# Graph attention layer: the residual added by DVE from PSUM, and statistics of two rows in one instruction

**Profile.** How to read it: one execution, slowest core, us unless ns; L and a number is a source line. 1 busy time by engine, 2 the same in 40 slices (tenths; PEclk the granted TensorE clock), 3 DMA queues, 4 the chain that set the end, 5 groups by cost and what they waited for, 6 DMA issues and landing times.

```text
span 742.5 us, 22145 instructions
## 1 busy us (share of the span) xinstructions
PE 659.2 (89%) x5575; PEld 584.2 (79%) x5575; DVE 598.1 (81%) x2578; ACT 580.8 (78%) x1676; POOL 493.4 (66%) x521
## 2 busy tenths in 40 slices
PE   1026988999999989999989999989999999999986
PEld 1015977988987878888978898877988988888854
DVE  3134667989988978999988989778999999989793
ACT  0015987998888978999969999877999999889632
POOL 3577777777777777777777777765777777772000
PEclk9999997999998998999999999989999999999998
DMA  1445777587776877777767778757777887786233
GB/s 32 67 115 136 175 166 170 121 187 184 179 184 159 186 181 163 177 177 180 177 160 181 179 184 188 183 134 163 190 184 181 185 192 183 175 187 163 71 89 77
DMA packets 211713, 118.14 MB, mean 159 GB/s; under 512 B 86619, under 2 KB 203388, under 8 KB 211568
## 3 DMA queue, kind: packets, MB, share of 16 engines
q1 hardware_dynamic: 194672, 82.96, 45.7%
q0 software_dynamic: 16896, 33.58, 21.4%
HBM read 89.68 MB, written 26.76 MB: 157 GB/s over the span
## 4 chain that ended last, share of the span: by engine, by line
PE 48%; SPq 19%; DMA 11%; issue 8%; DVE 8%; ACT 3%; POOL 2%; ACTq 0%; DVEq 0%; POOLq 0%
PE p_out L1214 10%; PE p_out L1217 9%; PE p_h L1234 9%; SPq L649 7%; PE p_att L1257 6%; PE p_src L1265 4%; DMA xs<-in_x_dram,idx 4%; PE p_att L1252 3%; SPq L646 3%; PE p_node L1270 3%; DMA xn<-in_x_dram 2%; SPq L636 2%; PE p_h L1240 2%; SPq L708 2%; SPq L655 2%
## 5 line engine op out<-in xcount | busy, mean ns | idle before, releaser
L748 POOL DMA_INDIRECT xs<-in_x_dram,idx x500 | 477.7, 955 | 163.8 <-issue 144.7
L1126 ACT ACTIVATE rs<-xs,negmean 128x128 f32<-128x128 f32 x500 | 160.7, 401 | 109.2 <-DVE negmean L879 104.0
L1217 PEld LDWEIGHTS p_out<-v,mask 128*100 128x100 f32 x944 | 121.5, 172 | 65.0 <-issue 64.4
L865 DVE BATCH_NORM_STATS2 moments<-xs 128x6 f32<-128x128 f32 x500 | 133.6, 282 | 43.6 <-DMA xs<-in_x_dram,idx 32.5
L1130 ACT ACTIVATE rn<-xn,negmean 100x128 f32<-100x128 f32 x500 | 158.9, 396 | 0.0
L1234 PE MATMUL p_h<-w_h,rsT 128*128 128x132 f32 x1000 | 143.6, 290 | 9.6 <-ACT efT L1163 9.6
L869 DVE BATCH_NORM_STATS2 moments<-xn 100x6 f32<-100x128 f32 x500 | 121.5, 277 | 35.0 <-DMA xn<-in_x_dram 34.5
L1234 PEld LDWEIGHTS p_h<-w_h,rsT 128*128 128x128 f32 x1000 | 130.9, 202 | 10.2 <-issue 10.2
L1214 PE MATMUL p_out<-xn,ident 100*100 100x512 f32 x236 | 132.0, 642 | 4.7 <-ACT o L1149 4.6
L1217 PE MATMUL p_out<-v,mask 128*100 128x128 f32 x944 | 127.3, 279 | 0.0
L1257 PE MATMUL p_att<-w_tgt,rnT 128*100 128x4 f32 x1000 | 108.3, 231 | 0.0
(11 more groups left out here) (122 smaller groups left out, 756.7 us busy)
## 6 DMA issues: line engine op xcount, KB each, us to landing
xn<-in_x_dram SPq DMA_DIRECT2D x125, 200.0 KB
out_dram<-o SPq DMA_DIRECT2D x125, 200.0 KB
ef<-in_edge_attr_dram SPq DMA_DIRECT2D x500, 32.0 KB
rel_row<-relative_node_scratch SPq DMA_DIRECT2D x125, 100.0 KB
xs<-in_x_dram,idx POOLq DMA_INDIRECT x500
same_as_before_scratch<-hs SPq DMA_DIRECT2D x4, 252.0 KB
flags<-same_as_before_scratch SPq DMA_DIRECT2D x25, 40.3 KB
hs<-in_dst_dram SPq DMA_DIRECT2D x1, 195.3 KB
```

The lines of the kernel that those rows point to most:

```text
L748: gp.indirect_dma_start(out=xs[:, s.at % GB, i, :], out_offset=None, in_=x, in_offset=bass.IndirectOffsetOnAxis(ap=idx[:, b, u:u + 1], axis=0)
L865: nc.vector.bn_stats(flat[:, u, 0, :], xs[:, s.at % GB, i, :]).then_inc(stats_raw, 1)
L1126: last = nc.scalar.activation(rs[:, s.at % SHORT, i, :], xs[:, s.at % GB, i, :], ACT.Relu, scale=2.0, bias=negmean2[:, s.at % SHORT, i, 0:1])
L1217: last = nc.tensor.matmul(sums_bank[0:NT, i, :], mask[:, s.at % SHORT, i, :], v[:, s.at % SHORT, i, :], start=False, stop=i == GU - 1)
```

**Timings so far.**

| what | value |
|---|---|
| median of three runs | 739.81 us (736.03 to 743.42) |
| the profiled execution's own time | 744.2 us |
| span of the profile | 742.5 us |
| PE busy | 659.2 us (89%) |
| DVE busy | 598.1 us (81%) |
| ACT busy | 580.8 us (78%) |
| GpSimd busy | 493.4 us (66%) |
| L1214, matmul of identity and xn (x236) | 132.0 us |
| L1149, ACT's copy of o (x118) | 67.8 us |
| L865, statistics of xs (x500) | 133.6 us |
| L869, statistics of xn (x500) | 121.5 us |
| GpSimd waiting for ACT's rs | 12.5 us |
| DVE waiting for loads of xn, of xs | 34.5 us, 32.5 us |

**Task.**

```python
h = jnp.maximum(_layernorm(x, axis=-1), 0.0)
hh = (h @ W_node.T).reshape(N, H, HD)           # H = 4, HD = 32
e = (edge_attr_64 @ W_edge.T).reshape(E, H, HD)
att = jnp.sum(jnp.concatenate([hh[src], hh[dst], e], -1) * a, -1)
att = jnp.where(att > 0, att, 0.2 * att)
m = jnp.maximum(segment_max(att, dst), 0.0)
ex = jnp.exp(att - m[dst])
denom = segment_sum(ex, dst) + (E - deg)[:, None] * jnp.exp(-m)
w = ex / denom[dst]
out = x + segment_sum(w[:, :, None] * hh[src], dst).reshape(N, 128)
```

**Patch.**

- The residual is no longer a matmul. PE's four matmuls of the sums write the bank with start and stop of their own, and DVE adds xn to the bank and writes o, right behind the means of its step. ACT's copy of o is gone.
- One statistics instruction reads two rows interleaved, so that the sums of even and odd elements which it keeps apart are those of the two rows. There are four instead of eight a step. ReLU's bias is then the mean itself without a scale of 2, and the variance needs no combination of two halves: two operations a batch instead of six.
- Two small operations stand behind each statistics instruction in place of one.
- The load that overwrites xn waits for the output instead of the sum.

```diff
 def load_nodes(s):
-    wait(sp, sums_done, s.value(1, 1 - LONG))
+    wait(sp, out_ready, s.value(1, 1 - LONG))

 def statistics(s, small_part):
-    for i, u in enumerate(range(us.start, us.stop)):
-        nc.vector.bn_stats(flat[:, u, 0, :], xs[:, s.at % GB, i, :]).then_inc(stats_raw, 1)
-        small_part(i)
+    for i in range(0, GU, 2):
+        u = us.start + i
+        nc.vector.bn_stats(flat[:, u // 2, 0, :],
+                           xs[:, s.at % GB, i:i + 2, :].rearrange("p u d -> p d u")).then_inc(stats_raw, 1)
+        small_part(i)
+        small_part(i + 1)
...

 def means(s):
-    nc.vector.scalar_tensor_tensor(negmean2[...], half[:, :, :, 0, 1], -1.0, half[:, :, :, 1, 1], ALU.mult, ALU.subtract)
+    nc.vector.tensor_scalar(negmean[...], pairs, -1.0, None, ALU.mult)

+def outputs(s):
+    b, us = place(s)
+    dve.wait_ge(sums_done, s.value(1, 1))
+    wait(dve, out_stored[s.at % GB], s.turns(GB, 16))
+    nc.vector.tensor_tensor(o[:, s.at % GB, :, :], bank_of_sums(s)[0][0:NT, :, :], xn[:, b, us, :],
+                            ALU.add).then_inc(out_ready, 1)

 def variances(s, n):
     if n == 0:
-        nc.vector.tensor_tensor(r4, half[:, :, :, 0, 1], half[:, :, :, 1, 1], ALU.subtract)
-        nc.vector.tensor_tensor(var4, half[:, :, :, 0, 2], half[:, :, :, 1, 2], ALU.add)
+        nc.vector.tensor_scalar(var, moments[:, b, :, :, :, 2], 1.0 / D, EPS, ALU.mult, ALU.add)
     elif n == 1:
-        nc.vector.tensor_tensor(r4, r4, r4, ALU.mult)
-        nc.vector.tensor_scalar(var4, var4, 4.0 / D, 4.0 * EPS, ALU.mult, ALU.add)
-    elif n == 2:
-        nc.vector.tensor_tensor(var4, var4, r4, ALU.add)
-    elif n == 3:
         nc.vector.tensor_scalar(rstd.bitcast(i32), ...)

 DVE, step(t, at):
     means(t)
...
+    if within(t + -COPIED):
+        outputs(t + -COPIED)
     small_part(2 * GU)
     masks(t + -WEIGHED)

 ACT, relu_rows(s):
-    nc.scalar.activation(rs[...], xs[...], ACT.Relu, scale=2.0, bias=negmean2[...])
+    nc.scalar.activation(rs[...], xs[...], ACT.Relu, bias=negmean[...])
 ACT, step(t, at):
-    act.wait_ge(sums_done, s.value(1, 1))
-    wait(act, out_stored[s.at % GB], s.turns(GB, 16))
-    nc.scalar.copy(o[:, s.at % GB, :, :], bank_of_sums(s)[0][0:NT, :, :]).then_inc(out_ready, 1)

 PE, sums(s):
-    pe.wait_ge(node_loaded[s.at % LONG], s.turns(LONG, 16, 16))
-    nc.tensor.matmul(sums_bank[0:NT, :, :], ident[0:NT, 0:NT], xn[:, b, us, :], start=True, stop=False)
     pe.wait_ge(v_ready, s.value(1, 1))
     for i in range(GU):
         last = nc.tensor.matmul(sums_bank[0:NT, i, :], mask[...], v[...],
-                                start=False, stop=i == GU - 1)
+                                start=True, stop=True)
```

More of the change, by code:

```diff
@@ L461, in gat_layer @@
         maskT = sb("maskT", [NT, BR, BU, P], bf16)
-        moments = sb("moments", [P, BR, BU, 2, 2, 3])
+        moments = sb("moments", [P, BR, BU // 2, 2, 2, 3])
         rstd = sb("rstd", [P, BR, BU, 2])
@@ L497, in gat_layer @@
         efT = sb("efT", [P, SHORT, 2, P])
-        negmean2 = sb("negmean2", [P, SHORT, GU, 2])
+        negmean = sb("negmean", [P, SHORT, GU // 2, 2, 2])
         rs = sb("rs", [P, SHORT, GU, D])
@@ L503, in gat_layer @@
         v = sb("v", [P, SHORT, GU, D])
-        var4 = sb("var4", [P, BU, 2])
-        r4 = sb("r4", [P, BU, 2])
+        var = sb("var", [P, BU, 2])
+        root = sb("root", [P, BU, 2])
         tgt = sb("tgt", [NT, BU, H])
@@ L577, in gat_layer @@
         gathers_begun = sem("gathers_begun")
-        idx_ready, var4_ready, guess_ready, rstd_steps = sem("idx_ready"), sem("var4_ready"), sem("guess_ready"), sem("rstd_steps")
+        idx_ready, var_ready, guess_ready, rstd_steps = sem("idx_ready"), sem("var_ready"), sem("guess_ready"), sem("rstd_steps")
         tgt_steps, tgt3_ready, z3_done = sem("tgt_steps"), sem("tgt3_ready"), sem("z3_done")
@@ L766, in _ @@
             nc.vector.tensor_copy(pivot[:, :], dst_a[:, :].rearrange("p (c e) -> p c e", c=BC)[:, :, BL - 1]).then_inc(pivots_cast, 1)
-            nc.vector.memset(moments[:, :, :, :, :, :].rearrange("p b u a c m -> p (b u a c m)"), 0.0)
+            nc.vector.memset(moments[:, :, :, :, :, :].rearrange("p b q a u m -> p (b q a u m)"), 0.0)
             nc.vector.memset(headmask[:, :], 0.0).then_inc(pre, 1)
@@ L862, in statistics @@
                 dve.wait_ge(src_gathered[s.at % GB], s.turns(GB, 16 * GU, 16 * GU))
-                flat = moments[:, b, :, :, :, :].rearrange("p u a c m -> p u a (c m)")
-                for i, u in enumerate(range(us.start, us.stop)):
-                    nc.vector.bn_stats(flat[:, u, 0, :], xs[:, s.at % GB, i, :]).then_inc(stats_raw, 1)
+                flat = moments[:, b, :, :, :, :].rearrange("p q a u m -> p q a (u m)")
+                for i in range(0, GU, 2):
+                    u = us.start + i
+                    nc.vector.bn_stats(flat[:, u // 2, 0, :],
+                                       xs[:, s.at % GB, i:i + 2, :].rearrange("p u d -> p d u")).then_inc(stats_raw, 1)
                     small_part(i)
+                    small_part(i + 1)
                 dve.wait_ge(node_loaded[s.at % LONG], s.turns(LONG, 16, 16))
-                for i, u in enumerate(range(us.start, us.stop)):
-                    nc.vector.bn_stats(flat[0:NT, u, 1, :], xn[:, b, u, :]).then_inc(stats_raw, 1)
+                for i in range(0, GU, 2):
+                    u = us.start + i
+                    nc.vector.bn_stats(flat[0:NT, u // 2, 1, :],
+                                       xn[:, b, u:u + 2, :].rearrange("n u d -> n d u")).then_inc(stats_raw, 1)
                     small_part(GU + i)
+                    small_part(GU + i + 1)
             def means(s):
                 b, us = place(s)
-                half = moments[:, b, us, :, :, :]
+                pairs = moments[:, b, us.start // 2:us.stop // 2, :, :, 1]
                 wait(dve, node_relu, s.value(1, 1 - SHORT))
-                dve.wait_ge(stats_raw, s.value(2 * GU, 2 * GU))
-                nc.vector.scalar_tensor_tensor(negmean2[:, s.at % SHORT, :, :], half[:, :, :, 0, 1], -1.0, half[:, :, :, 1, 1],
-                                               ALU.mult, ALU.subtract).then_inc(means_ready, 1)
+                dve.wait_ge(stats_raw, s.value(GU, GU))
+                nc.vector.tensor_scalar(negmean[:, s.at % SHORT, :, :, :], pairs, -1.0, None, ALU.mult).then_inc(means_ready, 1)
             def masks(s):
@@ L915, in variances @@
                 b, _ = batch_of(s)
-                half = moments[:, b, :, :, :, :]
-                k = lambda n: s.turns(GB, 4 + 3 * NEWTON, n)
                 if n == 0:
                     dve.wait_ge(means_ready, s.turns(GB, GB, GB))
-                    nc.vector.tensor_tensor(r4[:, :, :], half[:, :, :, 0, 1], half[:, :, :, 1, 1], ALU.subtract).then_inc(rstd_steps, 1)
-                    nc.vector.tensor_tensor(var4[:, :, :], half[:, :, :, 0, 2], half[:, :, :, 1, 2], ALU.add).then_inc(rstd_steps, 1)
+                    nc.vector.tensor_scalar(var[:, :, :].rearrange("p (q u) a -> p q a u", u=2), moments[:, b, :, :, :, 2], 1.0 / D, EPS, ALU.mult, ALU.add).then_inc(var_ready, 1)
                 elif n == 1:
-                    dve.wait_ge(rstd_steps, k(2))
-                    nc.vector.tensor_tensor(r4[:, :, :], r4[:, :, :], r4[:, :, :], ALU.mult).then_inc(rstd_steps, 1)
-                    nc.vector.tensor_scalar(var4[:, :, :], var4[:, :, :], 4.0 / D, 4.0 * EPS, ALU.mult, ALU.add).then_inc(rstd_steps, 1)
-                elif n == 2:
-                    dve.wait_ge(rstd_steps, k(4))
-                    nc.vector.tensor_tensor(var4[:, :, :], var4[:, :, :], r4[:, :, :], ALU.add).then_inc(var4_ready, 1)
-                elif n == 3:
-                    dve.wait_ge(var4_ready, s.turns(GB, 1, 1))
-                    nc.vector.tensor_scalar(rstd[:, b, :, :].bitcast(i32), var4[:, :, :].bitcast(i32), -0.5, float(0x5F3759DF),
+                    dve.wait_ge(var_ready, s.turns(GB, 1, 1))
+                    nc.vector.tensor_scalar(rstd[:, b, :, :].bitcast(i32), var[:, :, :].bitcast(i32), -0.5, float(0x5F3759DF),
                                             ALU.mult, ALU.add).then_inc(guess_ready, 1)
@@ L940, in inverse_deviations @@
                 elif n <= 3 * NEWTON:
-                    dve.wait_ge(rstd_steps, s.turns(GB, 4 + 3 * NEWTON, 4 + n))
+                    dve.wait_ge(rstd_steps, s.turns(GB, 3 * NEWTON, n))
                 if n < 3 * NEWTON and n % 3 == 0:
-                    nc.vector.tensor_tensor(r4[:, :, :], r, r, ALU.mult).then_inc(rstd_steps, 1)
+                    nc.vector.tensor_tensor(root[:, :, :], r, r, ALU.mult).then_inc(rstd_steps, 1)
                 elif n < 3 * NEWTON and n % 3 == 1:
-                    nc.vector.scalar_tensor_tensor(r4[:, :, :], r4[:, :, :], -0.5, var4[:, :, :], ALU.mult, ALU.mult).then_inc(rstd_steps, 1)
```

(12 more changed lines are left out.)

**Predicted.** Three engines run almost abreast in the bulk; DVE was to pass GpSimd and become the limit. From 740 us, +16 for DVE's pace, -10 for stalls and -3 for the drain gave 743 us, range 726 to 757.

**After the run.** Slower: a run takes 2.5% more time than it did.

The changed kernel takes 756.15 us (median of four runs, 755.29 to 763.53) against 738.27 us before, measured with it: ratio 1.0254, 95% interval 1.0168 to 1.0341. It is slower by about 18 us. The two profiled executions are only 11 us apart (755.33 and 744.2 us), because that of the kernel before lay 6 us above its median; this matters for every comparison of the two traces.

The account below looks back on a forecast made before the run.

Parts of the forecast that it names:

- slower by over 1%: Outcome class of the whole forecast, chance 0.32; beside it, faster by over 1% had 0.25 and within 1% 0.43.
- DVE's pace: In the bulk, DVE rises to 5.1 us a step, passing GpSimd by about 0.15 us over some 110 steps: +16 us.
- The statistics: On DVE, eight cost 1.6 us and four 1.4, gain spent on dependent small operations; shorter variances give back 0.7 us a batch.
- 10 us of stalls that PE's slack would remove: In the bulk, PE loses 1.1 us of work a step, and its slack removes stalls: about -10 us.
- The drain: At the kernel's end, PE's part shrinks and DVE's grows; the last 22.5 us go by PE's sums: -3 us.
- The theory of the experiments: In the follow-up runs: DVE's time alone sets the new pace, and PE's relief is worth nothing in time.

**Why the prediction was wrong.**

**The forecast.** It was 743 us, about no change, between 726 and 757, for a kernel that takes 756.15 us: inside the range, 1 us under its upper end, but the sum came out 13 us short, and the measured slowing by 2.5% (1.7 to 3.4%) was given a chance of 0.32 as "slower by over 1%".

**Main cause, foreseen but outweighed in the sum.** The addition makes DVE the slowest engine. With nothing but a spare addition of 667 ns a step put on DVE, which no engine waits for, the kernel before went from 738.1 to 755.68 us, as much as the whole loss. The residual moved to DVE without the new statistics took 766.14 us, 10 us more than that, and the new statistics bring it to 756.15: 17.6 for DVE's time, 10 more that the move brings beside its relief of PE and ACT (DVE's waits for PE's sums are 5 us of it), 10 back from the statistics. With three quarters of the addition taken out of the changed kernel and the rest left alone it took 742.23 us.

**DVE's pace: right.** The prediction put DVE at 5.1 us a step against GpSimd's 5.0 and the cost at 16 us. A batch of five steps takes 25.65 us in the steady stretch of the trace (607.53 to 633.18), 5.13 us a step; over the 109 steps of the bulk that is 14 us. (Two readings behind it were a little off: the batch of 24.1 us that the pace before was read from holds another wait of 0.20 us, and PE's 4.8 us a step is that of a batch at the full clock; over the bulk PE was busy for 5.07 us a step.)

**The statistics: right in the main.** Four instructions in place of eight were forecast to give DVE little beside the shorter variances, 0.7 us a batch in all. Alone they left the time where it was (737.98 against 738.1 us). Their rows fell by 51 us of busy time, the engine's busy time only by 15 us, and beside the addition they shorten DVE's median batch, waits taken off, from 26.15 to 25.79 us. In a row of independent statistics the next one starts about 0.2 us behind a short one of 282 ns and 0.33 us behind a long one of 422 ns, so the rows count overlaps twice; and where two dependent small operations now stand together the second waits for the end of the first, starting 0.21 us behind it in place of 0.10 to 0.13 us for an independent one. The Trainium skill, Perfetto Trace Analysis, Optimizing Scalar/DVE Operations, says that about half of a DVE instruction's fixed cost in the profile overlaps with the next instruction. The trace agrees roughly: 128 elements more cost 140 ns, which leaves 142 ns fixed (an estimate), and some 80 of them overlap (282 ns in the row, 0.2 us apart). The Trainium skill, VectorE: DVE Perf Modes, Rules for kernel authors, advises to lower the number of chained operations rather than their semaphores. Here the waits show beside the number: four operations fewer in the variances and half as many statistics took only 0.6 us of DVE's busy time off a batch, as more of the small operations then stood at a wait; the pairs of rows show this, no run isolates it.

**The step that failed: 10 us of stalls that PE's slack would remove.** The prediction took 10 us off for stalls in the bulk that PE's free time would end. Nothing of it came. In an execution of 738 us with the old residual the 109 steps of the bulk take 560.2 us, 15 more than at 5.0 us each; in the changed kernel they take 574.5 us, again 15 more than at 5.13 us each. With 0 in place of the 10, 14 for the pace and 3 for the drain the sum is 738 + 14 + 3 = 755 us.

Two things were wrong in the term. First, the stalls were not of PE's making. GpSimd's waits for the ReLU rows, the few that could come back, were 12.5 us before; after the change they are 18.5 us, and 19.7 us with a quarter of the addition, where GpSimd has the slowest pace again. DVE's three stops at the turns of the loop stayed, 8.8 us in all, and they cost either kernel about the same: by the starts of DVE's means, twenty steps with such a stop take 104 to 105 us with the old residual, against 98 to 101 behind the last stop; in the changed kernel 106 to 107, against 102.5 to 103. Much of DVE's other waiting before, 55 us in the bulk with the stops, was no loss at all, since DVE had 23.4 us of work in a batch and the gathers took 25.

Second, PE's free time was already spent. DVE now stands in program order before PE's sum, and frees the bank for the next one, so each waits for the other (the coupling). With PE's matmul put back into the changed kernel, its result unused, the time rose from 756 to 792.57 us, and DVE waited 38.5 us for PE's sums instead of 5.7. PE then waits for DVE once in most batches, 0.7 to 0.9 us; in a batch followed in the trace, its granted clock was 0.54 for 3.4 us behind such a wait, and the matmuls of a sum took 1.91 us instead of 1.04. The relief is worth much in the new form, but only against the new waits, and doesn't cover them: with the old statistics the kernel with relief and coupling (766.14 us) is 10 us slower than the one with the spare addition, which has neither (755.68 us). The theory of the experiments, that the relief is worth nothing, fell with the matmul put back.

**The drain: wrong in sign.** It was put 3 us shorter and became 3 us longer (54.9 us against 51.9 in an execution of 738 us with the old residual). DVE was busy 44 of its 55 us. With a quarter of the addition it is 49.5 us long, so the forecast held for PE's part and took DVE's too lightly. More of the sums ran slow besides: after PE had waited 4.83 us for DVE's weights, the matmuls of a sum took 2.0 us instead of 1.1, and the granted clock over the drain was 0.79 (0.94 before).

**What stays open.** The traces of the two kernels are 11 us apart and their medians 18; I read the rest as the kernel before's slow profiled execution, since the trace of another kernel at 738 us, with the same residual, closes the sum to 17.3 us. The lower clock of the bulk (0.94 against 0.97) costs nothing in the steady stretch of the changed kernel, where a batch at 0.93 and the next at 1.00 both take 25.65 us; its part in the other batches and in the drain was not isolated. Of the 10 us between the residual moved alone and the spare addition, only about 7 are accounted for by DVE's waits and its busy time.

**What to carry to other kernels.**

When three engines run within 5% of each other, cost a move by the engine that receives the work: DVE had about 23.4 us of work in a batch against a limit of 25 us, and the addition's 0.6 us in each of five steps was more than that margin. Work that leaves an engine that is not the limit buys time only where someone waits for that engine, and a move that puts two in-order engines in each other's way can use up what it frees.

Don't subtract an engine's waits as recoverable while another engine sets the pace, and don't read the gain of fewer instructions from the sum of their rows; take the distance between starts and the busy time of the engine as a whole.

**What the runs showed of the hardware.**

- The new form of statistics over two rows at a stride took 422 ns for 256 elements, against 282 ns for 128 in a row, 1.09 ns for each element more. The addition, without such a stride, took 285 ns at 128 columns and 683 at 512, 1.04 ns each. So hardly any price of the stride shows; 256 elements in a row were not run.
- The granted clock didn't follow PE's load alone. It was 0.964 in the kernel before, 0.926 in the changed one and 0.914 with a quarter of the addition. With PE's matmul put back into the last it was 0.969, and that kernel was slower nevertheless (754.95 against 742.23 us); with the matmul put back into the changed kernel it stayed at 0.928, although PE was busy 87% of the span. There a wait of PE of 0.73 us for DVE was followed by 3.4 us at 0.54.
- DVE stopped three times for 2.3 to 3.4 us at the turns of the loop in the bulk, in each of four kernels (8.8, 9.6, 8.9, 7.9 us in all), with no releaser in the profile but "issue". The Trainium skill, Runtime: NRT & Kernel Launch, Instruction fetch mechanics, says that a taken branch out of the instructions already fetched holds an engine until the target has come. Three stops at three turns of the loop agree with that, though no run here changed the loop.
